# Buffers and order of work in a state-space mixer: a decay ring in SBUF and input products in place in PSUM

**Trace summary.** One profiled execution on the slowest core, in us unless ns is written; L12 is line 12 of the kernel. 1 busy time (PEld: TensorE's weight loads), 2 busy tenths in 40 slices (PEclk: granted clock), 3 DMA queues, 4 the chain that ended last, 5 costly groups with the idle time before them and its releaser, 6 DMA issues. The chain is left out here.

```text
span 2160.0 us, 32210 instructions
## 1 busy us (share of the span) xinstructions
PE 1929.2 (89%) x10866; PEld 1146.3 (53%) x10866; DVE 1381.6 (64%) x1732; ACT 934.2 (43%) x1136; POOL 1289.4 (60%) x847
## 2 busy tenths in 40 slices
PE   6999999999999999999969999994787878886657
PEld 3555555555555555555547887872443434332347
DVE  5656666566665666666624444432788989899875
ACT  2454554554545545455433323224555463542231
POOL 2777777777777777777742222220668586685552
PEclk9999999999999999999988999997799999999975
DMA  2211010110111101101111121103233433433210
GB/s 91 98 45 44 29 44 34 44 44 29 44 38 40 44 29 44 47 31 44 54 47 63 49 97 49 53 5 128 88 137 127 142 122 127 146 131 134 98 59 30
DMA packets 49431, 148.36 MB, mean 69 GB/s; under 512 B 6305, under 2 KB 7329, under 8 KB 47969
## 3 DMA queue, kind: packets, MB, share of 16 engines
q1 hardware_dynamic: 49376, 147.68, 19.8%
HBM read 124.33 MB, written 23.33 MB: 68 GB/s over the span
## 5 line engine op out<-in xcount | busy, mean ns | idle before, releaser
L315 POOL TENSOR_TENSOR a_acc<-a_acc,a_e 128x1024 f32<-128x1024 f32 (+3 forms) x256 | 502.0, 1961 | 88.3 <-ACT a_e L373 76.3
L373 ACT ACTIVATE a_e<-a_ps 128x1024 f32<-128x1024 f32 (+3 forms) x384 | 345.9, 918 | 339.1 <-PE a_ps L489 184.6
L1307 POOL TENSOR_TENSOR m_hc<-m_hs,m_cs 128x1024 f32<-128x1024 f32 x128 | 302.8, 2369 | 155.3 <-DVE m_hs L1645 140.1
L504 PE MATMUL a_po<-a_e,a_v 128*64 128x512 f32 (+3 forms) x1536 | 334.6, 549 | 0.7 <-ACT a_e L373 0.5
L1645 DVE TENSOR_TENSOR_SCAN m_hs<-m_pa,m_px 128x1024 f32<-128x1024 f32 x128 | 292.9, 2288 | 32.6 <-issue 18.8
L315 POOL TENSOR_TENSOR a_acc<-a_e 128x1024 f32<-128x1024 f32 x64 | 153.2, 2394 | 226.4 <-ACT a_e L373 226.4
L575 DVE TENSOR_REDUCE a_part<-a_ps 128x2 f32<-128x1024 f32 (+3 forms) x256 | 252.2, 1017 | 55.0 <-PE a_ps L458 54.9
L1530 PE MATMUL m_py<-m_hc,m_idf 128*128 128x512 f32 x512 | 253.6, 620 | 6.4 <-POOL m_hc L1307 6.2
L1336 ACT ACTIVATE m_pa<-m_dt,m_av 128x1024 f32<-128x1024 f32 x128 | 143.2, 1119 | 263.8 <-DVE m_hs L1645 263.7
L1518 PE MATMUL m_pb<-m_xs,m_sl 128*128 128x512 f32 x256 | 100.7, 477 | 99.0 <-DVE m_px L1638 98.7
L504 PEld LDWEIGHTS a_po<-a_e,a_v 128*64 128x64 f32 x1536 | 95.8, 136 | 166.9 <-issue 109.8
(11 more groups left out here) (200 smaller groups left out, 3435.3 us busy)
## 6 DMA issues: line engine op xcount, KB each, us to landing
m_cs<-readout_rows SPq DMA_DIRECT2D x128, 512.0 KB, 3.7
a_xb<-in_xT SPq DMA_DIRECT2D x32, 512.0 KB, 4.1
attended<-a_ots SPq DMA_DIRECT2D x64, 256.0 KB, 2.0
f_ot<-attended SPq DMA_DIRECT2D x8, 2048.0 KB, 8.0
a_w<-in_wpk SPq DMA_DIRECT2D x32, 257.0 KB, 2.7
a_e<-in_xT SPq DMA_DIRECT2D x4, 512.0 KB, 7.9
f_xt<-in_x_tok SPq DMA_DIRECT2D x8, 256.0 KB, 7.9
f_raw<-in_w_hid SPq DMA_DIRECT2D x2, 1024.0 KB, 8.7
```

The source lines that it names most:

```text
L315: pool.tensor_tensor(acc[:, c, :, lo:BANK], before[:, :, lo:BANK], e[:, slot, :, lo:BANK], ALU.add).then_inc(add_done, 1)
L373: act.activation(e[:, slot, :, lo:BANK], ps[:, at, :, lo:BANK], ACT.Exp).then_inc(s_free, 1)
L504: m = pe.matmul(po[h * DK:(h + 1) * DK, lo:BANK], v[:, slot, j, h * DK:(h + 1) * DK], e[:, exp_no(0, c, j) % ESLOTS, h, lo:BANK], start=(j ...
L1307: pool.tensor_tensor(hc[:, s % HC, :], hs[:, s % HS, :], cs[:, s % CS, :], ALU.mult).then_inc(hc_done, 1)
```

**Timings so far.**

| what | before |
|---|---|
| median time of 3 runs | 2161.13 us (2160.85 to 2165.5) |
| the profiled execution's own time | 2161.82 us |
| its span | 2160.0 us |
| PE busy | 1929.2 us (89%) |
| DVE busy | 1381.6 us (64%) |
| ACT busy | 934.2 us (43%) |
| POOL busy | 1289.4 us (60%) |
| DVE busy from 1700 to 1800 us | 90.04 us |
| recurrence on DVE, m_hs, x128 | 292.9 us, mean 2288 ns |
| input product on DVE, m_px, x128 | 153.6 us, mean 1200 ns |
| readout product on POOL, m_hc, x128 | 302.8 us, mean 2369 ns |
| decay on ACT, m_pa, x128 | 143.2 us, mean 1119 ns |

**Reference program.**

```python
xz = x @ in_proj_w.T
x_inner, z = jnp.split(xz, 2, axis=-1)
x_conv = silu(causal_conv(x_inner, conv_w) + conv_b)      # 256 channels, 4 taps
x_dbl = x_conv @ x_proj_w.T                               # dt_lr (8), B_ssm (16), C_ssm (16)
dt = softplus(dt_lr @ dt_proj_w.T + dt_proj_b)
dA  = exp(einsum('bld,dn->bldn', dt, A))                  # the decay
dBx = einsum('bld,bln->bldn', dt * x_conv, B_ssm)         # the input product
h_t = dA_t * h_(t-1) + dBx_t                              # the recurrence over the tokens
y_t = einsum('bdn,bn->bd', h_t, C_t)                      # the readout
y = y + x_conv * D_param
return y * silu(z) @ out_proj_w.T
```

**Change tried.** The decay goes into a ring of three SBUF tiles. The input product is written over the broadcast, in place, in two PSUM tiles, and the SBUF ring of products is gone. VectorE computes the product of step s right before the recurrence of step s; the broadcast into a tile waits for the recurrence that read it last. GpSimd's softplus pieces come at every second step, those of the second channel block in the first steps of the sequence that uses them. ScalarE's gates and several other pieces, the normalising and the store move by one to three steps; for the first sequence the gates come after the steps have begun.

```diff
-    XT, PX, HS, HC, CS = 3, 3, 3, 3, 4
+    FIRST, SECOND = (22, 24, 26, 28), (1, 3, 5, 7)
+    XT, PA, PB, HS, HC, CS = 3, 3, 2, 3, 3, 4
...
-        px = sb("m_px", [P, PX, CTX], F32)
+        pa = sb("m_pa", [P, PA, CTX], F32)
...
-        pa = ctx.enter_context(nc.psum_tensor("m_pa", [P, CTX], F32))
-        pb = ctx.enter_context(nc.psum_tensor("m_pb", [P, CTX], F32))
+        pb = ctx.enter_context(nc.psum_tensor("m_pb", [P, PB, CTX], F32))
...
-                    if k == 12 and b > 0:
+                    if k == 14 and b > 0:
                         store(b - 1)
...
-            for part in range(4):
-                softplus(0, 1, part)
...
-                    if b + 1 < BATCH and 22 <= k < 26:
-                        softplus(b + 1, 0, k - 22)
-                    if b + 1 < BATCH and 26 <= k < 30:
-                        softplus(b + 1, 1, k - 26)
+                    if b + 1 < BATCH and k in FIRST:
+                        softplus(b + 1, 0, FIRST.index(k))
+                    if k in SECOND:
+                        softplus(b, 1, SECOND.index(k))
...
-                if s:
-                    act.wait_ge(scan_done, s)
-                act.activation(pa[:, :], dt[:, b % 2, c, :], ACT.Exp, scale=av[:, c * NS + n:c * NS + n + 1]).then_inc(a_done, 1)
+                if s >= PA:
+                    act.wait_ge(scan_done, s - PA + 1)
+                act.activation(pa[:, s % PA, :], dt[:, b % 2, c, :], ACT.Exp, scale=av[:, c * NS + n:c * NS + n + 1]).then_inc(a_done, 1)
...
-                if k in (1, 2):
-                    tokens_hi(b, k - 1)
-                elif k == 9:
+                if k in (2, 3):
+                    tokens_hi(b, k - 2)
+                elif k == 10:
                     gated_input(b, 0)
                     exp_table()
-                elif k == 13:
+                elif k == 14:
                     gated_input(b, 1)
                     exp_table()
-                elif k in (16, 17):
-                    projected(b, k - 16)
-                elif 20 <= k < 23:
-                    softplus(b, 0, k - 20)
-                elif 23 <= k < 26:
-                    softplus(b, 1, k - 23)
-                elif k == 27:
+                elif k in (17, 18):
+                    projected(b, k - 17)
+                elif 21 <= k < 24:
+                    softplus(b, 0, k - 21)
+                elif 26 <= k < 29:
+                    softplus(b, 1, k - 26)
+                elif k == 30:
                     gate(b, 0)
                     exp_table()
-                elif k == 29:
+                elif k == 31:
                     gate(b, 1)
                     exp_table()
...
-            for k in range(3, STEPS):
+            for k in range(4, 30):
                 ahead(0, k)
             act.wait_ge(set_ok, 5)
             for b in range(BATCH):
                 for k in range(STEPS):
                     step(STEPS * b + k)
+                    if b == 0 and k in (1, 2):
+                        ahead(0, 29 + k)
...
-                if s:
-                    pe.wait_ge(px_done, s)
+                if s >= PB:
+                    pe.wait_ge(scan_done, s - PB + 1)
                 for half in range(HALVES):
-                    m = pe.matmul(pb[:, half_of(half)], sl[:, n * P:(n + 1) * P], xs[:, b % 2, half_of(half)], start=True, stop=True)
+                    m = pe.matmul(pb[:, s % PB, half_of(half)], sl[:, n * P:(n + 1) * P], xs[:, b % 2, half_of(half)], start=True, stop=True)
...
-                elif k == 24:
+                elif k == 26:
                     project_z(b, 0)
-                elif k == 28:
+                elif k == 29:
                     project_z(b, 1)
...
-            for k in range(STEPS):
+            for k in range(26):
...
             spread_b(0)
             spread_b(1)
+            for k in range(26, STEPS):
+                ahead(0, k)
...
-                if s >= PX:
-                    dve.wait_ge(scan_done, s - PX + 1)
-                dve.tensor_tensor(px[:, s % PX, :], pb[:, :], dtx[:, b % 2, c, :], ALU.mult).then_inc(px_done, 1)
+                dve.tensor_tensor(pb[:, s % PB, :], pb[:, s % PB, :], dtx[:, b % 2, c, :], ALU.mult).then_inc(px_done, 1)
...
-                dve.tensor_tensor_scan(hs[:, s % HS, :], pa[:, :], px[:, s % PX, :], 0.0, ALU.mult, ALU.add).then_inc(scan_done, 1)
+                dve.tensor_tensor_scan(hs[:, s % HS, :], pa[:, s % PA, :], pb[:, s % PB, :], 0.0, ALU.mult, ALU.add).then_inc(scan_done, 1)
...
-                elif k == 10:
+                elif k == 12:
                     normed(b)
...
-            inputs(0)
             for b in range(BATCH):
                 for k in range(STEPS):
                     s = STEPS * b + k
-                    if s + 1 < TOTAL:
-                        inputs(s + 1)
+                    inputs(s)
```

More of the change, by code:

```diff
@@ L1219, in state_space @@
         w_raw, taps_raw, mix_raw = hc[:, 0, 0:2 * NB * P], hc[:, 1, :], hc[:, 2, :]
-        wd_raw = px[:, 0, 0:NB * P]
+        wd_raw = pa[:, 0, 0:NB * P]
         sel_raw = hs[:, 0:2, :]
@@ L1396, in ahead @@
             def ahead(b, k):
-                if k in (1, 2):
-                    tokens_hi(b, k - 1)
-                elif k == 9:
+                if k in (2, 3):
+                    tokens_hi(b, k - 2)
+                elif k == 10:
                     gated_input(b, 0)
                     exp_table()
-                elif k == 13:
+                elif k == 14:
                     gated_input(b, 1)
                     exp_table()
-                elif k in (16, 17):
-                    projected(b, k - 16)
-                elif 20 <= k < 23:
-                    softplus(b, 0, k - 20)
-                elif 23 <= k < 26:
-                    softplus(b, 1, k - 23)
-                elif k == 27:
+                elif k in (17, 18):
[5 more added lines that the diff above has]
+                elif k == 30:
                     gate(b, 0)
                     exp_table()
-                elif k == 29:
+                elif k == 31:
                     gate(b, 1)
                     exp_table()
-            for k in range(3):
+            for k in range(4):
                 ahead(0, k)
```

**Forecast.** The prediction took VectorE to bound the mixer, with product and recurrence making 447 us over 128 steps. Savings of 9 + 17 + 9 + 3 + 6 less 9 us gave 35 us, so 2126 us, range 2112 to 2143.

**Effect.** The kernel now needs 1.2% less time.

| | before | after |
|---|---|---|
| median time | 2160.99 us (4 runs, 2160.63 to 2165.5) | 2136.2 us (4 runs, 2134.0 to 2136.91) |
| profiled execution's own time, its span | 2161.82 us, 2160.0 us | 2136.91 us, 2135.1 us |
| start of the first recurrence, in the span | 1526.26 us | 1521.94 us |
| from there to the start of the last recurrence | 512.65 us | 493.06 us |
| from there to the end of the span | 121.09 us | 120.1 us |

The ratio of the times is 0.9878 (95% interval 0.9863 to 0.9893): 24.8 us less. In the spans, 4.3 us were gained before the first recurrence, 19.6 us between the first and the last, and 1.0 us behind them.

What follows compares the result with a forecast made beforehand.

Steps and rivals of the forecast that it cites:

- The gap in a plain step: Between product and recurrence: a ring of three cuts 0.12 us to some 0.04, saving 9 us over some 110 steps.
- Long waits before the recurrence: VectorE's nine waits, 18.8 us, taken as ScalarE's longer jobs: the ring of three hides them, saving 17 us.
- The normalising product: VectorE's normalising two steps later removes the wait behind GpSimd's power, saving 8.9 us.
- Waits for the broadcast: VectorE's 5.3 us behind TensorE: a pair of product tiles gives the broadcast a longer window, saving 3 us.
- The new wait of the gating product: VectorE waits for the sum after the step just before: 1.3 us, seven times, 9 us lost.
- The start: Before the first step, gates stood ahead of the first broadcast: of about 8 us waiting for TensorE, 6 go.
- The rival: VectorE's PSUM writes slow product and recurrence 0.2 us each: 128 steps cost 51 us, giving 2177 us; slower had chance 0.06.

Runs made afterwards that it cites:

- with the ring alone: Kernel before with the decay in an SBUF ring of two instead of one PSUM tile, and the SBUF product ring two instead of three: 2297.36 us, ratio 1.0627.

**Why the prediction was right, and where its sizes were off.**

The prediction was 2126 us (2112 to 2143, faster with a chance of 0.91); 2136.2 us were measured. The direction and the range hold; 24.8 us were gained instead of 35.

**The main cause.** VectorE bounds the mixer with a product and a recurrence per step, and the time went down since the exponential is ready when the recurrence wants it: 15.2 us of long waits before the recurrence and 8 us of short gaps are gone. With the decay ring cut from three tiles to one and all else left, the kernel took 2175.3 us: the ring is worth 39 us and is needed for any gain. It is not enough. With ring, product tiles and order of steps kept but all pieces of preparation back in their old steps, the kernel took 2193.7 us, 1.4% slower than before. The new order (product right before its recurrence, broadcast behind a recurrence) makes TensorE later, ScalarE works in program order, and a piece that waits for TensorE holds up the exponentials behind it: 15.09 us of standing at one softplus piece, and then 4.65 us of VectorE's at the recurrence. The pieces had to move with it. Ring and moves together give the 24.8 us; take either out, and the kernel is slower than before. The moves alone in the old order, and the new order by itself, were not run.

**The gap in a plain step** was put at 0.08 us of 3.53, 9 us in all. Right: steps come every 3.45 us, the recurrence 1.24 instead of 1.32 us behind the product; some 100 steps make 8 us.

**Long waits before the recurrence**, 18.8 us, of which the ring was to remove 17: 15.2 went. A wait of 1.21 us is left in each of three sequences, where ScalarE's softplus piece comes late. The attribution was the weak point: the prediction gave this to the ring and nothing to moving the pieces. The trace before agrees on what these waits are: in all nine the exponential had just ended when the recurrence began, in eight of them 0.09 us before. Three are of 3.4 us, behind a softplus piece that waits for GpSimd, and six of 1.4 to 1.7 us, behind gates. One of the three, in the kernel before:

```profile
1751.90 1.11 ACT L1376 ACTIVATE m_ex<-m_pr,m_cv 128x1024 f32<-128x1024 f32 x1 [3.69 <-POOL m_tq L1291]
...
1753.91 1.12 ACT L1336 ACTIVATE m_pa<-m_dt,m_av 128x1024 f32<-128x1024 f32 x1
...
1755.12 2.29 DVE L1645 TENSOR_TENSOR_SCAN m_hs<-m_pa,m_px 128x1024 f32<-128x1024 f32 x1 [3.41 <-issue]
```

These three, 10.2 us, went by the moved pieces and not by the ring: with the ring cut to one tile and the pieces moved they stayed away, and with the ring but the old places they were 4.4 us each. Between the first and the last recurrence, all long waits before the recurrence came to 43.7 us with the ring but the old places (21.8 named for the exponential, 21.9 unnamed). So 15.2 us close to the 17 do not bear out the attribution: the ring alone would not have given them.

**The normalising product**, moved from step 10 to 12, was to give 8.9 us. This is the term most mis-sized. The wait of 2.97 us went three times, but the eight products now begin beside GpSimd's readout product and take 3.32 us instead of 2.14: net 1.9 us a sequence, 5.6 us. Putting it back alone cost 8.6 us (2144.8 us), 3 us of them by slower steps near by.

**Waits for the broadcast**, 5.3 us, of which 3 were to go: 4.2 went.

**The new wait of the gating product** was put at 1.3 us seven times, 9 us. Measured 10.0 us where there were 0.5, as derived: the broadcast and the sum (1.88 us, begun 0.58 us after the broadcast) now follow the recurrence, and VectorE is there 1.4 us too early. With this product one step later the kernel took 2128.6 us, 7.6 us less.

**The start** was to give 6 us and gave 4.3 in the two profiles. The 8.71 us of waiting for the first broadcast are gone, but a wait of 2.70 us for the first exponential has come, and the preparation ended 4.0 us later than in the profile before, 1.0 us of that already from the layer in front. That lateness need not be the change's: of five kernels with the new start, two began their first recurrence at 1517.7 and 1517.9 us and three, the kernel after among them, at 1521.5 to 1521.9. What goes with it in the rows is TensorE's granted clock from 1480 to 1490 us, a mean over its levels of 1.2 and 2.4 GHz as a share of the higher: 0.84 and 0.85 in those two, 0.60 to 0.64 in the three. The kernel before had 0.84 there, and with the old start a clock of 0.69 went with 1528.9 us. At like clock the new start is some 7 to 8.6 us earlier, an estimate from these times, by which the predicted 6 us were low. Why the clock differed there is open.

**Not booked** at all were 3.3 us in the steps: 1.7 us for tokens and 1.0 us for a broadcast in the first sequence, behind the gates that now stand between its first steps, and 0.6 us at a residual.

The sum from first to last recurrence is 8 + 15.2 + 5.6 + 4.2 - 9.5 - 3.3 = 20.2 us, against 19.6 us in the two spans.

**The rival**, VectorE slower by writing to PSUM, did not come: the product took 1209 ns instead of 1200, the recurrence 2285 instead of 2288.

**What to carry to other kernels.**

When the event that starts one engine's work moves to a later one, look in the program of every in-order engine that waits for its results: the pieces there may have to move later too, as here, where the kernel took 2193.7 us without the moves and 2136.2 with them. A buffer ring hides a late producer only until it is empty. Before moving a wait away, ask which engine will then run beside the instruction that waited. Where VectorE bounds a step and GpSimd reads SBUF at the same time, give VectorE's long instruction at most one input in SBUF: with the decay ring in SBUF and the product left in SBUF too, the kernel took 2297 us.

**What the runs showed of the hardware that was not expected.**

- A recurrence of VectorE with both inputs in SBUF took 3206 ns in the mean beside GpSimd, and 2.29 us with GpSimd idle; with one input in PSUM it took 2285 to 2288 ns in the mean, whichever of the two it was. The Trainium skill, page "SBUF — State Buffer", section "Who interferes with whom", says that a VectorE instruction with two SBUF inputs contends with a GpSimd instruction that reads SBUF, and that the order of issue decides which of two contending ones is blocked. The trace agrees: the recurrence that began 1.20 us before GpSimd's product ended was 1.06 us longer. It goes the other way too: 30 instructions of GpSimd that came while a recurrence had 2.2 us to run took 4.33 to 4.37 us, where its products otherwise take about 2.37.
- The same section of the Trainium skill counts tensor_scalar among the instructions that can contend. Here eight of them (128x128) took 3.32 us when they began beside GpSimd's product and 2.14 us without; the first of the eight took 1529 ns and ended with GpSimd's product, the median is 342.
- A VectorE instruction that depends on the one in front starts later than one that doesn't: the recurrence began 1.24 us after the product that feeds it (in the kernel after), and 1.14 us after one that doesn't, where nothing else held it (six times in the kernel before, 86 times with the ring alone). The product itself is shown as 1.20 to 1.23 us.
- The exponential took 1119 ns into PSUM (before) and 1147 ns into SBUF (after), in the mean.
